# One unit of the final combine moved from TensorE to GpSimd, and one rstd moved between GpSimd's last stores

**Trace summary.** The page is one execution under the profiler, slowest core; times in us unless marked ns, Lnnn a source line. Parts: engine busy times, 40 slices in busy tenths (PEclk is TensorE's granted clock), DMA queues, the critical chain, the costliest instruction groups (busy, mean ns, idle before and its releaser), DMA issues.

```text
span 699.3 us, 23272 instructions
## 1 busy us (share of the span) xinstructions
PE 662.1 (95%) x9314; PEld 564.5 (81%) x9314; DVE 530.7 (76%) x1565; ACT 426.0 (61%) x846; POOL 246.0 (35%) x271
## 2 busy tenths in 40 slices
PE   3899999999999999999999999999988999999995
PEld 2677878888888788888888888888768989999983
DVE  4867787787878778878878887798787678666674
ACT  4565576548456855766484568546644756666646
POOL 6200013124312511431244025114314667766664
PEclk9999999999999999999999999999999999999998
DMA  8340010001000100100010001001031224354536
GB/s 250 95 75 17 3 32 17 17 19 48 24 14 13 51 29 11 55 17 17 17 49 17 20 15 32 17 11 36 6 78 52 75 71 140 102 146 137 156 138 183
DMA packets 46521, 40.27 MB, mean 58 GB/s; under 512 B 9104, under 2 KB 41232, under 8 KB 46416
## 3 DMA queue, kind: packets, MB, share of 16 engines
q1 hardware_dynamic: 35360, 25.25, 13.0%
q0 software_dynamic: 4784, 10.39, 4.3%
q10 hardware_dynamic: 6272, 3.16, 1.5%
HBM read 23.12 MB, written 15.66 MB: 55 GB/s over the span
## 4 chain that ended last, share of the span: by engine, by line
PE 77%; DVE 12%; ACT 6%; issue 2%; DMA 1%; POOL 0%; DVEq 0%; ACTq 0%; POOLq 0%
PE banks_o L720 9%; PE banks_sc L561 8%; PE banks_o L542 6%; PE banks_o L552 4%; PE bank_u L535 4%; PE bank_u L567 3%; PE bank_q L434 3%; PE bank_q L436 3%; PE bank_q L435 3%; PE banks_sc L446 2%; PE bank_k L434 2%; DVE work L1255 2%; PE bank_k L436 2%; PE bank_k L435 2%; PE banks_sc L434 2%
## 5 line engine op out<-in xcount | busy, mean ns | idle before, releaser
L1721 POOL DMA_INDIRECT routed_rows<-routed,slot x64 | 63.3, 989 | 149.6 <-PE banks_sc L561 118.6
L825 ACT ACTIVATE work<-bank_u 128x384 f32<-128x384 f32 x64 | 31.5, 492 | 110.5 <-PE bank_u L567 110.5
L1271 DVE TENSOR_TENSOR work<-banks_sc,causal 128x1024 f32<-128x1024 f32 x64 | 77.9, 1218 | 2.3 <-PE banks_sc L561 1.1
L720 PE MATMUL banks_o<-w,work 128*128 x624 | 76.2, 275 | 0.0
L561 PE MATMUL banks_sc<-work 64*64 64x128 f32 x2048 | 70.0, 273 | 5.5 <-ACT v_aug L825 0.8
L720 PEld LDWEIGHTS banks_o<-w,work 128*128 128x128 f32 x624 | 72.9, 192 | 0.3 <-issue 0.2
L542 PE MATMUL banks_o<-v_aug,work 128*64 128x65 f32 x2048 | 70.7, 221 | 0.0
L1255 DVE SCALAR_TENSOR_TENSOR work<-bank_q,work 128x512 f32<-128x512 f32 x64 | 43.7, 683 | 31.3 <-ACT work L890 31.1
L1689 POOL TENSOR_SCALAR ve<-mv 128x4 f32<-128x4 f32 x24 | 4.7, 196 | 176.2 <-DVE mv L1137 176.0
L561 PEld LDWEIGHTS banks_sc<-work 64*64 64x64 f32 x2048 | 56.8, 133 | 11.1 <-issue 9.9
L542 PEld LDWEIGHTS banks_o<-v_aug,work 128*64 128x64 f32 x2048 | 65.3, 138 | 0.0
(11 more groups left out here) (324 smaller groups left out, 1793.6 us busy)
## 6 DMA issues: line engine op xcount, KB each, us to landing
work<-in_L_attn_x SPq DMA_DIRECT2D x16, 256.0 KB, 4.4
work<-routed_rows SPq DMA_DIRECT2D x20, 132.0 KB, 2.6
xg_more<-routed_rows SPq DMA_DIRECT2D x19, 132.0 KB, 2.2
stage<-in_L_ffn_w SPq DMA_DIRECT2D x8, 256.0 KB, 2.6
moe_input<-routed SPq DMA_DIRECT2D x8, 256.0 KB, 2.7
work<-moe_input ACTq DMA_DIRECT2D x8, 256.0 KB
v_aug<-expert_results SPq DMA_DIRECT2D x4, 512.0 KB, 6.9
out<-work SPq DMA_DIRECT2D x6, 256.0 KB, 3.3
```

The lines of the kernel that those rows point to most:

```text
L720: mm = pe.matmul(Y[t % 2][:, blk(k)], hTe[t % 2][:, f, blk(k)], w2[:, bass.ds(e[t] * F + f * D, D)], start=(f == 0), stop=(f == NF - 1))
L1271: dve.tensor_tensor(am_all, sc_banks.rearrange("p (x s) -> p x s", s=P), causal[:, :].unsqueeze(1).broadcast_to([P, 2 * CH, P]), ALU.mult) ...
L1721: pool.indirect_dma_start(rows_d, bass.IndirectOffsetOnAxis(slot[:, k, c:c + 1], 0), routed[:, c, k, :], None).then_inc(sct, 16)
```

**Timings so far.**

| | before |
|---|---|
| time, median of 3 runs | 701.61 us (701.47 to 701.83) |
| the profiled execution: time / span | 701.06 us / 699.3 us |
| granted TensorE clock, mean | 0.997 of full speed |
| busy share PE / DVE / ACT / POOL | 95% / 76% / 61% / 35% |
| last tile's matmuls end, TensorE sums the units | 676.4 us, 676.3 to 692.0 us |
| GpSimd's last store ends | 681.27 us |
| ScalarE applies the units | 682.57 to 695.56 us |

**Task.**

```python
def _layernorm(x, axis=-1, eps=1e-05):
    m = jnp.mean(x, axis=axis, keepdims=True)
    v = jnp.var(x, axis=axis, keepdims=True)
    return (x - m) / jnp.sqrt(v + eps)
...
    x = L0_attn_x
    x = _layernorm(x + _L0_attn_ref(x, ...), axis=-1)
    # _L0_ffn_ref: sum over a token's top two experts of
    #   gate weight * (relu(x @ w1 + b1) @ w2 + b2)
    x = _layernorm(x + _L0_ffn_ref(x, ...), axis=-1)
    return x
```

**Patch.** Unit 2 is no longer summed by TensorE, which keeps seven units (3 to 9) with one bank each. GpSimd adds its two expert rows to `xc`, the first after the stores of tile 35, the second after those of tile 36, and VectorE takes the statistics of unit 2 from `xc` after waiting for both. After the stores of tile 37 GpSimd does `unit_rstd(0)`, which stood behind the stores of tile 38. On VectorE `unit_shift(0)` goes ahead of `unit_stats(1)` and `unit_shift(1)` ahead of `unit_stats(3)`. ScalarE and SyncE keep their code; ScalarE reads unit 2 from `xc` instead of a bank.

```diff
-BY_PE = list(range(2, 10))
+BY_PE = list(range(3, 10))
...
-            bk = (bkB, bkY, bkF, bkC, bkE, bkA, bkH, bkG)[BY_PE.index(u)]
+            bk = (bkB, bkY, bkF, bkC, bkE, bkA, bkH)[BY_PE.index(u)]
...
                 if u in BY_PE:
                     rows = unit_bank(u)
                     dve.wait_ge(c_mm, BY_PE.index(u) + 1)
+                elif u == 2:
+                    dve.wait_ge(z_pool, 2)
...
+            unit_shift(0)
             unit_stats(1)
             unit_stats(2)
-            unit_shift(0)
+            unit_shift(1)
             unit_stats(3)
-            unit_shift(1)
             unit_stats(4)
             unit_shift(2)
             unit_stats(5)
...
             for t in range(9, TILES):
                 store(t)
-            for u in TURN:
+                if t == TILES - 4:
+                    pool.wait_ge(ld_x3, 16 * B)
+                    pool.wait_ge(ld_z[2], 16)
+                    pool.tensor_tensor(unit_rows(2), unit_rows(2), unit_pairs(2, 0), ALU.add).then_inc(z_pool, 1)
+                if t == TILES - 3:
+                    pool.wait_ge(z_pool, 1)
+                    pool.tensor_tensor(unit_rows(2), unit_rows(2), unit_pairs(2, 1), ALU.add).then_inc(z_pool, 1)
+                if t == TILES - 2:
+                    unit_rstd(0)
+            for u in TURN[1:]:
                 unit_rstd(u)
```

More of the change, by code:

```diff
@@ L276, in build @@
         ld_z = [sem(f"ld_z{u}") for u in range(len(UNITS))]
-        z_sum, c_sb, c_mm, c_st, c_mv, c_ve, c_r, c_nm, c_out = (
-            sem(n) for n in ("z_sum", "c_sb", "c_mm", "c_st", "c_mv", "c_ve", "c_r", "c_nm", "c_out"))
+        z_sum, z_pool, c_sb, c_mm, c_st, c_mv, c_ve, c_r, c_nm, c_out = (
+            sem(n) for n in ("z_sum", "z_pool", "c_sb", "c_mm", "c_st", "c_mv", "c_ve", "c_r", "c_nm", "c_out"))
         out_st = sem("out_st")
```

**Predicted.** No single engine was taken as the limit at the kernel's end. The last u_nmr moves 2.2 us to 696.5 us; with half of ScalarE's last 1.50 us, applying ends 1.7 us later: 703.3 us, range 701.4 to 704.7.

**Effect.** Change in run time: +0.46%.

The changed kernel takes 705.03 us (median, 703.78 to 705.80) against 701.67 us before (700.96 to 703.11). The ratio is 1.0046, 95% interval 1.0036 to 1.0056, so it is slower, by more than the 0.2% that the forecast took as its mark. The profiled execution took 705.05 us with a span of 703.3 us, against 701.06 and 699.3 us.

What follows compares the result with a forecast made beforehand.

Steps and rivals of the forecast that it cites:

- TensorE's shorter list: On TensorE before unit 7: about 2.6 us of matmuls removed only enlarges a wait for the load of unit 7.
- The delay of GpSimd's last store: GpSimd's last stores: 3.55 us of added work, about 1.34 us hidden in two gaps, last store ends 2.2 us later.
- The path of the loads: After the last store: loads of units 6 to 9, sums, statistics and last u_nmr all follow 2.2 us later.
- a second path: VectorE waits for rstd of unit 0, then rstd of unit 1 behind delayed stores; ScalarE ends about 1.1 us late.
- The end on ScalarE: After the last u_nmr: half of ScalarE's last 1.50 us counted, applying ends at 697.25 us instead of 695.56.
- The strongest way to the other side: Kernel end: additions fit gaps, last store moves under 1 us, shorter list and earlier unit 0 count; 701.0 us, no own chance.

**Why the prediction was right in its direction and too small in its size.**

The forecast was 703.3 us (701.4 to 704.7), slower by 1.7 us. Measured were 705.03 us and, timed once more, 704.64 us, slower by 3.1 to 3.4 us. The main cause of the loss is TensorE's clock: it idled 3.4 us between the sums of unit 5 and those of unit 6 (units are the ten parts of the final combine), fell to half clock, and ran most of the sums of two units at that level. With the gap filled by unused matmuls and the instructions of the change kept, the kernel took 702.88 us, 1.15 us more than before, and the combine, counted from the start of the last tile's second layer to the last u_nmr (the tile with minus mean times rstd), was 1.70 us shorter in the trace. By the medians the filled gap gives back 1.8 to 2.2 us (705.03 or 704.64 less 702.88), by the ratios 1.4 to 1.8 us (0.0020 or 0.0026 of 701.6 us). In the first pair of traces the combine's 2.65 us are 2.17 us from the later store, less 1.07 us that TensorE's shorter list gives back, plus 1.55 us of slower sums; in a second trace of the changed kernel the slower sums cost 2.62 us and the combine 3.68.

- **The delay of GpSimd's last store** was forecast as 3.55 us of added work, less 1.34 us of idle time, 2.2 us. It was 2.17 us, from an addition of 1.28 us, one of 1.27 and an rstd of 1.05. This step was right.
- **TensorE's shorter list** is the step that failed, in both directions. The prediction said that TensorE waits for the load of unit 7 anyway, "so this only enlarges a wait", and put the list at nothing. First, there was hardly a wait: in the kernel before TensorE reached unit 6 without one and started unit 7 only 0.15 us after the sum of unit 6 (688.02 against 687.44 us plus the 0.43 us by which such pairs follow each other), so its own list was on the path. With only the shorter list the gap was 1.32 us, the clock stayed at full level, the combine was 1.07 us shorter and the kernel 0.9 us faster than before (it also left out the additions of that unit). Second, a wait was priced as harmless, and it isn't: behind the long one the granted clock fell, and pairs of matmuls that took 0.59 us took 1.06 us. Removing 2.6 us of sums and delaying the loads by 2.2 us add up in the same gap. With only the rstd moved, which delays the last store by 1.04 us, TensorE had no gap, and the kernel took 0.6 us more, within its uncertainty. With the additions and the shorter list, but the rstd in its old place, the gap was 2.34 us, half clock followed and the loss was 1.15 us. The Trainium skill describes this in "TensorE: Matmul & The Clock Gate", section "HAM oscillation — how this bites in real kernels": a wait for DMA between groups of matmuls makes the engine start the next group at its low clock. The traces here agree in the main, with 0.50 granted behind the gap of 3.44 us and 1.00 when the gap was filled. They differ in two points: the page's example has waits of 3 to 5 us, and here a wait of 2.34 us was followed by 0.50 too; and in three of the four traces with the fall the first sums behind the gap still ran at full clock.
- **The path of the loads** was taken to carry the 2.2 us of the later store one to one to the last u_nmr. The carrying was right, the start was not. Against the kernel with the shorter list alone, whose stores are in their old place, the filled gap leaves a store 2.22 us later and a last u_nmr 2.02 us later. Against the kernel before it is only 0.95 us, because TensorE's longer list there hid about 1.1 us of the delay. The prediction also named a second path, through the rstd of unit 1 behind the delayed store and through ScalarE, with about 1.1 us. In the kernel with the filled gap ScalarE indeed applies from the third unit on without a pause, but both paths end within about 0.1 us of each other there, so the 0.95 us can't be given to one of them. The median time of these loads from issue to landing was 5.0 us before and 3.7 us after; why was not tested.
- **The end on ScalarE** was shortened by about half a microsecond in the sum, as if ScalarE had slack behind the last u_nmr. It has not: the last apply ended 1.27 us after the last u_nmr before, and 1.26 us after it in the changed kernel. This error made the forecast 1.7 us where its own terms said 2.2.
- **The strongest way to the other side**, a time of 701.0 us because the additions fit into gaps, did not occur: the last store moved by 2.17 us. The gain from TensorE's shorter list that it counted on is real, 1.07 us in the trace, but here the later store and the clock took more than that.
- **The trace pair** shows a further 1.30 us ahead of the combine, most of it from half clock near 526 us, in code that the change doesn't touch. The fall comes in six of eight traces. It comes behind a stretch in which TensorE was busy for only 0.47 of 2 us, but in the kernel with the filled gap TensorE was busy for 0.50 of the same 2 us and the clock stayed up, so what decides it stays open.

Left open: how often the fall near 526 us occurs in either kernel. The mean granted clock of each execution gives a hint: it is 0.997 or more in 7 of 50 executions of the kernel before (median 700.88 us) and lower in 43 (median 701.73 us), so the trace of the kernel before, without the fall, is probably the rarer case. In the kernel with the filled gap it is 0.998 in 4 of 11 executions, which may flatter its median by some tenths of a us; the 1.70 us of the combine are free of this. The 3.1 to 3.4 us by which the medians differ lie between the 2.65 and the 3.68 us of the two traces' combines; how often the low clock lasts for the longer time was not counted.

**What to carry to other kernels.**

When work is taken off TensorE just ahead of a wait for a load, work out how long the engine will idle and not only what then waits for the load: here half clock followed gaps of 2.3 us and more, and the sums behind them were on the last path. Before a wait is called one, look whether the engine really idles there: here its own list was what held the path, and shortening it gave back 1.1 us. The same slack hides delays only as long as the list is long, so two such edits have to be priced together: here the moved rstd cost 0.22 us of the combine with eight units on TensorE and 1.09 us with seven. Ahead of a store that later loads wait for, keep additions off the engine that issues it, even if it idles between stores: of 3.6 us that were added, 1.4 us fit into the idle time.

**What the runs showed of the hardware.**

- The granted clock of TensorE stood at 0.50 behind gaps of 2.34, 2.36, 3.35 and 3.44 us ahead of unit 6, and at 1.00 behind gaps of 1.32 and 0.30 us. It came back after 3.4 us of matmuls at the low level in three traces and after 5.6 us in one. From the start of unit 6 to the last u_nmr that cost 1.5 us and 2.6 us against 7.57 us at full clock.
- The same addition of 128x512 values took 1.27 to 1.28 us on GpSimd and 0.68 us on VectorE. The Trainium skill, "GPSIMD Engine Reference", section "Key points", says that VectorE is about twice as fast for such work; the traces agree, at 1.9 times. VectorE idled for 3.29 us in the changed kernel before the first rstd came; whether the additions would have cost less there was not tried.
